# Causal score blocks packed into 192 columns an image, with odd chunks' token halves swapped on the partitions

**Profile.** How to read it: one execution, slowest core, us unless ns; L and a number is a source line. 1 busy time by engine, 2 the same in 40 slices (tenths; PEclk the granted TensorE clock), 3 DMA queues, 4 the chain that set the end, 5 groups by cost and what they waited for, 6 DMA issues and landing times.

```text
span 624.5 us, 21817 instructions
## 1 busy us (share of the span) xinstructions
PE 538.3 (86%) x8872; PEld 426.3 (68%) x8872; DVE 500.8 (80%) x1072; ACT 337.9 (54%) x652; POOL 353.3 (57%) x251
## 2 busy tenths in 40 slices
PE   2993299999889989999889989999889989888685
PEld 1672278866767768866767768867767768776564
DVE  1452989969979979969989979969979979869776
ACT  4752335547558734547558734448568733236344
POOL 0000566788809635788808645787818545987500
PEclk9998579999999999999999999999999999889888
DMA  6424422001153532001152532001161320000006
GB/s 211 153 77 108 67 69 70 2 3 44 55 115 64 136 69 66 8 2 44 56 134 45 139 68 68 4 3 45 64 135 34 80 59 2 2 3 3 1 2 136
DMA packets 77671, 38.19 MB, mean 61 GB/s; under 512 B 69382, under 2 KB 76166, under 8 KB 76294
## 3 DMA queue, kind: packets, MB, share of 16 engines
q1 hardware_dynamic: 77314, 36.02, 21.9%
q10 hardware_dynamic: 260, 0.78, 0.4%
HBM read 20.02 MB, written 16.78 MB: 59 GB/s over the span
## 4 chain that ended last, share of the span: by engine, by line
PE 34%; DVE 25%; issue 19%; POOL 13%; ACT 3%; DMA 3%; SPq 1%; DVEq 0%; POOLq 0%; ACTq 0%
POOL st L494 5%; PE banks L1543 4%; PE pa L1275 4%; PE pa L1400 3%; POOL qk L526 3%; PE banks L1421 3%; POOL qk L525 3%; PE pa L1575 3%; DVE taps L840 3%; DVE qk L1143 3%; DVE terms L997 2%; PE banks L1456 2%; PE banks L1411 2%; PE banks L1361 2%; DVE st L810 2%
## 5 line engine op out<-in xcount | busy, mean ns | idle before, releaser
L494 POOL TENSOR_TENSOR st<-st,half 128x16 f32<-128x16 f32 x32 | 96.7, 3024 | 15.1 <-DVE st L812 14.3
L525 POOL TENSOR_TENSOR qk<-terms 128x256 f32<-128x256 f32 x64 | 47.8, 746 | 95.9 <-DVE terms L997 95.9
L733 ACT ACTIVATE terms<-banks,b1t 128x512 f32<-128x512 f32 x128 | 80.8, 683 | 34.9 <-PE banks L1543 34.8
L688 ACT ACTIVATE V<-pa 128x256 f32<-128x256 f32 x61 | 23.4, 383 | 118.0 <-DVE terms L997 118.0
L997 DVE TENSOR_TENSOR terms<-pa,trig 128x1024 f32<-128x1024 f32 x61 | 74.5, 1221 | 12.1 <-PE pa L1400 10.4
L1543 PE MATMUL banks<-xT,w1t 64*128 64x256 f32 x512 | 74.2, 410 | 1.3 <-issue 1.3
L489 POOL TENSOR_TENSOR xn<-X,st 128x1024 f32<-128x1024 f32 x19 | 36.2, 1903 | 66.4 <-DVE st L793 66.4
L1575 PE MATMUL pa<-w2t,terms 128*64 128x64 f32 x2048 | 72.8, 224 | 0.0
L1400 PE MATMUL pa<-wproj,xT 64*128 64x192 f32 x488 | 58.4, 358 | 14.2 <-ACT V L688 12.5
L1575 PEld LDWEIGHTS pa<-w2t,terms 128*64 128x64 f32 x2048 | 70.0, 140 | 0.0
L840 DVE TENSOR_TENSOR taps<-banks,cst 126x320 f32<-126x320 f32 (+1 forms) x104 | 45.4, 478 | 19.6 <-PE banks L1361 19.5
(11 more groups left out here) (178 smaller groups left out, 1170.9 us busy)
## 6 DMA issues: line engine op xcount, KB each, us to landing
X<-h_scratch SPq DMA_DIRECT2D x32, 256.0 KB, 4.8
out_dram<-yraw SPq DMA_DIRECT2D x32, 256.0 KB
h_scratch<-strip SPq DMA_DIRECT2D x48, 160.0 KB, 1.8
sq<-in_x_dram SPq DMA_DIRECT2D x7, 1024.0 KB, 5.5
trig<-in_position_tables_dram SPq DMA_DIRECT2D x2, 1024.0 KB, 6.6
yraw<-in_x_dram SPq DMA_DIRECT2D x1, 1024.0 KB, 8.0
cst<-in_small_constants_dram ACTq DMA_DIRECT2D x1, 759.5 KB
h_scratch<-strip SPq DMA_DIRECT2D x4, 128.0 KB, 1.7
```

The costliest lines, as they stand in the source:

```text
L494: nc.gpsimd.tensor_tensor(st[:, q, 4, :], st[:, q, 3, :], half[:, 0:2 * CQ], ALU.pow).then_inc(s_rstd, 1)
L525: nc.gpsimd.tensor_tensor(o[:, :, 0, :, :], a[:, :, 0, :, :], b[:, :, 1, :, :], ALU.subtract)
L733: nc.scalar.activation(hid[:, k % 2, h, :, :], ps[:, 2 * (k % 2):2 * (k % 2) + 2, 256 * h:256 * h + 256], ACT.Gelu_apprx_tanh, bias=b1t[:, ...
```

**Starting point.**

| | before |
|---|---|
| median of three runs | 625.93 us |
| profiled execution | 626.3 us, span 624.5 us |
| mean granted TensorE clock | 0.967 |
| PE (TensorE matmul) busy | 538.3 us, 86% |
| PEld (weight load, overlaps PE) | 426.3 us, 68% |
| DVE (VectorE) | 500.8 us, 80% |
| ACT (ScalarE) | 337.9 us, 54% |
| POOL (GpSimd) | 353.3 us, 57% |

**Computes.**

```python
def _reference_tuple_inner(x, W_Q, W_K, W_V):
    S = x.shape[1]
    D = get_D(GAMMA, S)          # GAMMA ** (n - m) where n >= m, else 0
    Q = xpos_rope(x @ W_Q, downscale=False)
    K = xpos_rope(x @ W_K, downscale=True)
    V = x @ W_V
    ret = jnp.einsum('bnd,bmd->bnm', Q, K) * D[None, :, :]
    out = jnp.einsum('bnm,bmv->bnv', ret, V)
    return (out, ret)

h = _L0_tok_ref(x, ...)                                       # involution
h = jnp.concatenate([cls_tok of every image, h], axis=1)
h = h + _L0_attn_ref(_layernorm(h, axis=-1), ...)             # retention
h = h + _L0_ffn_ref(_layernorm(h, axis=-1), ...)              # the routed half of the tokens
```

**Patch.** A chunk's two halves of 64 tokens change places on the partitions where the chunk is odd; the position tables, the router's tie mask, token loads and result stores follow. A load or store of a quarter of one image becomes three transfers, and the last pair's second image is stored from ScalarE's queue. With that, the three causal 64x64 blocks of each of a slot's two chunks (the fourth is zero) fit in 128 partitions by 192 columns an image. They are made by eight products of 64 keys, of 128 or 64 queries each, and the mask multiply reads 384 columns in place of 512. The output's products of key halves that are one causal block read 64 rows only, behind a new wait for the state products.

```diff
+            def by_halves(tokens, tile, q):
+                chunks = tokens.rearrange("(c l d) -> l c d", l=128, d=D)
+                lower, upper, cs = slice(0, 64), slice(64, 128), CQ * q
+                return ((chunks[:, cs:cs + CQ:2, :], tile[:, cs:cs + CQ:2, :]),
+                    (chunks[upper, cs + 1:cs + CQ:2, :], tile[lower, cs + 1:cs + CQ:2, :]),
+                    (chunks[lower, cs + 1:cs + CQ:2, :], tile[upper, cs + 1:cs + CQ:2, :]))
...
 load_tokens:
-                        sp.dma_start(X[:, u, cs, :], src[:, cs, :]).then_inc(s_xl[q], 16)
+                        for src, dst in by_halves(h_dram[pair(j) * 2 + u, :], X[:, u, :, :], q):
+                            sp.dma_start(dst, src).then_inc(s_xl[q], 16)
...
 store_result:
-                        sp.dma_start(dst[:, cs, :], yraw[:, u, cs, :]).then_inc(s_out, 16)
+                    for u in range(1 if is_last(j) else 2):
+                        for dst, src in by_halves(result_rows(j, u), yraw[:, u, :, :], q):
+                            sp.dma_start(dst, src).then_inc(s_out, 16)
...
 mask_scores:
-                nc.vector.tensor_tensor(RT[:, t % 2, :, :, :],
-                                        ps[:, 0:2, 0:256].rearrange("p u (c n) -> p u c n", c=2),
-                                        const("cmask").rearrange("p (c n) -> p c n", c=2).unsqueeze(1)
-                                        .broadcast_to([128, 2, 2, 128]),
+                nc.vector.tensor_tensor(RT[:, t % 2, :, :], ps[:, 0:2, 0:192],
+                                        const("cmask").unsqueeze(1).broadcast_to([128, 2, 192]),
                                         ALU.mult).then_inc(s_ret, 1)
...
 score:
-                for c in range(2):
+                for c, keys, queries, at0 in ((0, 0, slice(0, 128), 64), (0, 64, slice(64, 128), 128),
+                                              (1, 64, slice(0, 128), 0), (1, 0, slice(0, 64), 0)):
                     for u in range(2):
                         r = slice(64 * u, 64 * u + 64)
-                        last = mm(ps[:, u, 128 * c:128 * c + 128], QKT[r, t % QRING, c, 1, :],
-                                  QKT[r, t % QRING, c, 0, :], start=True, stop=True)
+                        last = mm(ps[keys:keys + 64, u, at0:at0 + queries.stop - queries.start],
+                                  QKT[r, t % QRING, c, 1, keys:keys + 64], QKT[r, t % QRING, c, 0, queries],
+                                  start=True, stop=True)
...
 output:
-                for c in range(2):
-                    for u in range(2):
-                        for hs in (slice(0, 64), slice(64, 128)):
-                            last = mm(retained[hs, u, c, :], RT[:, t % 2, u, c, hs],
-                                      V[:, t % VRING, c, 64 * u:64 * u + 64], start=False, stop=(c == 1))
+                lower, upper, both = slice(0, 64), slice(64, 128), slice(0, 128)
+                for blocks in (((0, upper, both, 128), (1, lower, both, 0)),
+                               ((0, lower, lower, 64), (1, upper, upper, 64))):
+                    if blocks[0][2] is lower:
+                        pe.wait_ge(s_fs, at(j, NSLOT, t + 1))
+                    for u, (c, hs, ks, at0) in itertools.product(range(2), blocks):
+                        last = mm(retained[hs, u, c, :], RT[ks, t % 2, u, at0:at0 + 64],
+                                  V[ks, t % VRING, c, 64 * u:64 * u + 64], start=False, stop=(ks is not both))
```

More of the change, by code:

```diff
@@ L1 @@
+import itertools
 from contextlib import ExitStack
@@ L43, in _layout @@
     at = 0
-    for name, n in (("ident", 128), ("cmask", 256), ("tri", 128), ("ones", 128), ("ymask", 64),
+    for name, n in (("ident", 128), ("cmask", 192), ("tri", 256), ("ones", 128), ("ymask", 64),
                     ("tmask", HS * WS), ("sel", 3 * PR * PC), ("blocks", 128),
@@ L65, in small_constants @@
     put("ident", 128, np.eye(128))
-    causal = (i[:, None] <= i[None, :]) * 1.0
-    put("cmask", 128, np.stack([causal * GAMMA ** -256.0, causal], axis=1))
-    put("tri", 128, (i[:, None] < i[None, :]) * 1.0)
+    causal = (i[:64, None] <= i[None, :64]) * 1.0
+    full, first = np.ones((64, 64)), GAMMA ** -256.0
+    put("cmask", 128, np.block([[causal, causal * first, full * first], [full, causal, causal * first]]))
+    before = (i[:, None] < i[None, :]) * 1.0
+    put("tri", 128, np.stack([before, np.roll(before, (64, 64), (0, 1))], axis=1))
     put("ones", 128, np.ones((128, 128)))
@@ L125, in position_tables @@
     for trig in (np.cos(ang), np.sin(ang)):
-        t = np.stack([trig * q, trig * k], axis=1)
-        out.append(t.reshape(NSLOT, 2, 128, 2, 32).transpose(2, 0, 3, 1, 4).reshape(128, CH, 64))
+        t = np.stack([trig * q, trig * k], axis=1).reshape(NSLOT, 2, 128, 2, 32)
+        t[:, 1] = np.roll(t[:, 1], 64, axis=1)
+        out.append(t.transpose(2, 0, 3, 1, 4).reshape(128, CH, 64))
     return np.ascontiguousarray(np.stack(out), dtype=np.float32)
@@ L175, in vit_tower @@
         ones_b = sb("ones_b", [128, 128], bf16)
-        tri_b = sb("tri_b", [128, 128], bf16)
+        tri_b = sb("tri_b", [128, 2, 128], bf16)
         half = sb("half", [128, 2 * CQ])
@@ L228, in vit_tower @@
         QKT = sb("QKT", [128, QRING, 2, 2, 128])
-        RT = scores[:, :, :].rearrange("p r (u c n) -> p r u c n", u=2, c=2)
+        RT = scores[:, :, 0:2 * 192].rearrange("p r (u n) -> p r u n", u=2)
         P = sb("P", [128, PRING, D])
@@ L290, in vit_tower @@
         s_sc, s_ret, s_o, s_h2 = sem("scores_done"), sem("ret_ready"), sem("retention_done"), sem("h2_ready")
+        s_fs = sem("states_read")
         s_prod, s_w = sem("router_products"), sem("router_sums")
@@ L300, in vit_tower @@
                     s_strd, s_sum, s_mean, s_cent, s_sq, s_ss, s_var, s_rstd, s_norm, s_base, s_xt, s_xte, s_qkv,
-                    s_rot, s_qk, s_v, s_tr, s_qkt, s_u, s_state, s_sc, s_ret, s_o, s_h2, s_prod, s_w, s_cmp, s_cnt,
+                    s_rot, s_qk, s_v, s_tr, s_qkt, s_u, s_state, s_sc, s_ret, s_fs, s_o, s_h2, s_prod, s_w, s_cmp, s_cnt,
                     s_chain, s_hid, s_gelu, s_y, s_yev, s_mul, s_fin, s_cls]
@@ L336, in asked_at_once, with result_rows @@
             return 2 ** BITS[n % NDIG] - 1 if n < 2 * NDIG else 1
+        def by_halves(tokens, tile, q):
[4 more added lines that the diff above has]
+                    (chunks[lower, cs + 1:cs + CQ:2, :], tile[upper, cs + 1:cs + CQ:2, :]))
+        def result_rows(j, u):
+            return out[pair(j) * 2 + u, 1:SEQ, :].rearrange("s d -> (s d)")
         def unit(n):
@@ L378, in vit_tower @@
         NORMS = 2 * LQ
-        NSTORED = 16 * (2 * LQ + 2)
+        NSTORED = 16 * (6 * LQ + 2)
         block = ctx.enter_context(nc.Block())
@@ L431, in load_tokens @@
                 for q in range(LQ):
-                    cs = slice(CQ * q, CQ * q + CQ)
                     for u in range(2):
-                        src = h_dram[bass.ds(pair(j) * 2 + u, 1), :].rearrange("a (c l d) -> l (a c) d", l=128, d=D)
-                        sp.dma_start(X[:, u, cs, :], src[:, cs, :]).then_inc(s_xl[q], 16)
+                        for src, dst in by_halves(h_dram[pair(j) * 2 + u, :], X[:, u, :, :], q):
+                            sp.dma_start(dst, src).then_inc(s_xl[q], 16)
             def store_result(j):
@@ L439, in store_result @@
                     sp.wait_ge(s_fin, at(j, LR, LR // LQ * (q + 1)))
-                    cs = slice(CQ * q, CQ * q + CQ)
-                    for u in range(2):
-                        dst = out[bass.ds(pair(j) * 2 + u, 1), 1:SEQ, :].rearrange("a (c l) d -> l (a c) d", l=128)
-                        sp.dma_start(dst[:, cs, :], yraw[:, u, cs, :]).then_inc(s_out, 16)
+                    for u in range(1 if is_last(j) else 2):
+                        for dst, src in by_halves(result_rows(j, u), yraw[:, u, :, :], q):
+                            sp.dma_start(dst, src).then_inc(s_out, 16)
             load_image((0, 0))
@@ L754, in ffn @@
                     act.dma_start(out[bass.ds(pair(j) * 2 + u, 1), 0, :], czz[:, D * u:D * u + D]).then_inc(s_out, 16)
+                if is_last(j):
+                    for q in range(LQ):
+                        act.wait_ge(s_fin, at(j, LR, LR // LQ * (q + 1)))
+                        for dst, src in by_halves(result_rows(j, 1), yraw[:, 1, :, :], q):
+                            act.dma_start(dst, src).then_inc(s_out, 16)
             act.dma_start(cst[:, :], consts).then_inc(s_cload, 16)
@@ L785, in ln_sum @@
                 if kind == 0:
-                    dve.wait_ge(s_xl[q], at(j, 32, 32))
+                    dve.wait_ge(s_xl[q], at(j, 96, 96))
                 else:
@@ L876, in _ @@
             nc.vector.tensor_copy(ones_b[:, :], const("ones"))
-            nc.vector.tensor_copy(tri_b[:, :], const("tri")).then_inc(s_setup, 1)
+            nc.vector.tensor_copy(tri_b[:, :, :].rearrange("p o l -> p (o l)"), const("tri")).then_inc(s_setup, 1)
             after(2)
@@ L1284, in count @@
```

(17 more changed lines are left out.)

**Predicted.** TensorE was taken to set the pace in the retention stage, with VectorE close behind. From 626 us, minus 3 for the mask multiply, minus 1 for the scores, plus 1 for the transfers gave 623 us, between 617.5 and 630.0.

**Outcome.** The kernel now needs 3.6% more time.

The changed kernel took 648.14 us (median of four runs, 644.68 to 650.06), against 624.80 us for the kernel before (median of four, 623.03 to 626.28). The ratio is 1.0359, with a 95% interval of 1.0327 to 1.0391: slower by about 23 us, and outside the range that was forecast. The profiled execution took 648.36 us with a span of 646.5 us and a mean granted clock of 0.948.

What follows compares the result with a forecast made beforehand.

Steps and rivals of the forecast that it cites:

- The transfers: Token loads and result stores, each cut from 8 to 24 an image pair: 1 us lost, first pair and end together.
- The end: Result stores at the kernel's end: no size of its own, only a share of the 1 us counted for cut transfers.
- The mask multiply: VectorE, retention stage: 0.135 us less, 64 times, 8.6 us; about a third, 3 us, counted as gain.
- The products: TensorE, retention stage: scores in 16 records of 64x64 tiles stay within about 0.05 us, 1 us gain; output no saving.
- The other side: TensorE: 64x64 score products not overlapping four at a time, 0.2 us more per slot, 637 us; slower by over 0.5%: 0.24.

**Why the prediction was wrong.**

The forecast was 623.0 us, between 617.5 and 630.0; the kernel took 648.14 us.

**The transfers: this step failed, and it is the main cause.** The prediction counted 1 us for cutting each token load and result store in three, "for the first pair and the end together", because the bytes are the same. The main cause of the loss is the token loads: with them alone put back to 8 whole transfers a pair, the changed kernel fell from 648.14 to 631.25 us; and with them alone cut into 24, the kernel before rose from 625.57 to 639.13 us. The queue's time goes by issues as well as by bytes: 24 issues of 64 or 128 KB took SyncE's queue 15.22 us in the first pair, where 8 of 256 KB took 7.66, while the busy share of the DMA engines, from the first issue to about the last landing, was 0.52 in place of 0.97.

The Trainium skill, "DMA: Bandwidth & Descriptors", section "Rules for kernel authors", says that two transfers to disjoint partition halves are no use, since both go over the same DMA engines, and asks for one 128-partition transfer. The trace agrees as far as the queue goes: with the loads alone cut, the two half-partition pieces of a quarter took 0.57 and 0.62 us to issue, and the piece with the bytes of both on 128 partitions about 0.60. That the halves share DMA engines no run here shows.

**Where it acts.** The second fault of that step was to count one pair only. The loads of pairs 1, 2 and 3 lie inside the feed-forward stage of the pair ahead, and looked hidden there. But VectorE's sums of the new tokens stand between two steps of the router in its program, and TensorE's counts and products wait for the router. The changed kernel's lag grew by 3.5, 4.8 and 5.3 us in these three stages, against 3.2 us at the first pair's load, of which half was made up later. In all, VectorE's wait for token loads went from 10.8 to 24.0 us. Behind such a wait the clock fell too. In the first pair's feed-forward stage VectorE waited 3.31 us, until 192.25 us, for the next pair's second quarter, and TensorE's next count for the router then came after 3.35 us of idle time, in place of 0.78. From 190.0 to 196.7 us TensorE was busy for 3.35 of 6.70 us, and from 196.7 to 200.0 us it was granted half of full speed, 1.2 GHz:

```profile
190.00:196.70 6.70, 3.35 (x70) 2.75 (x66) 4.18 (x12) 3.48 (x8) 3.16 (x3) 1.00 0.61 139
196.70:200.00 3.30, 3.30 (x44) 2.53 (x40) 3.16 (x8) 2.28 (x4) 3.22 (x2) 0.50 0.53 118
```

(The columns are the stretch in us, its length, busy us of PE, PEld, DVE, ACT and POOL with their instructions, then the granted clock, the DMA share and GB/s.) The same piece of work in the kernel before, from 186 to 196 us, ran at full clock, 2.4 GHz:

```profile
186.00:196.00 10.00, 9.22 (x186) 7.38 (x184) 8.60 (x21) 8.06 (x15) 7.64 (x4) 1.00 0.70 129
```

The clock was at half again for 3.4 and 6.8 us, from 340.0 and 483.4 us, in the next two of these stages; the kernel before had full clock in all three.

**The end: mis-sized.** The end had a share of that 1 us. With the stores put back as well, the kernel went from 631.25 to 628.01 us, so they cost 3.2 us by the medians. ScalarE's twelve issues stand behind its last eviction in program order and then take 7.86 us. The end behind VectorE's last instruction went from 4.22 to 8.57 us.

**The mask multiply: right in size, wrong in worth.** 8.6 us less on VectorE were forecast, and 681 - 549 = 132 ns, 64 times, make 8.5. A third of it was counted as gain. None of it showed: with loads and stores both put back to whole transfers, the packed scores alone gave a ratio of 1.0026 (0.9997 to 1.0055) to the kernel before. From the first to the last residual of a pair, the four retention stages took 51.7, 48.5, 48.5 and 52.8 us before and 51.7, 48.9, 48.9 and 51.9 after. In the stretch from 235 to 245 us of the kernel before, TensorE is busy for all of the 10.00 us, so time saved on VectorE is only idle time there. No run had the shorter multiply without the new products, so a small gain that the products took back can't be told from none.

**The products: small in sum, by errors that cancel.** The prediction counted 1 us of gain. It held that twice as many weight loads would eat up what 192 columns save over 256. In fact the scores did get shorter, 0.54 to 0.38 us from start to start. What took it back was the projection ahead of them (0.75 to 0.85) and the output, whose half-height products were forecast to cost nothing: 0.57 to 0.71 us. The step went from 3.12 to 3.16 us by the sum of the medians; over 64 slots that is an estimated 2 us of loss.

The starts of single records (medians over the steps) show where this time lies. The last record of the projection starts 0.60 us behind its first in both kernels, but the first score record follows 0.25 us later in place of 0.16; behind the last score record the state reads follow after 0.05 us in place of 0.17. So part of what the scores won and the projection lost is one gap that moved with the change of tile, from 64x128 to 64x64, to the front of the scores. In the output the records with 128 rows keep their pace. The first with 64 rows starts 0.15 us behind the last with 128, where 0.05 was usual, and the next pair comes 0.05 us late; the rest keep the old pace. So the output's loss lies at the change of tile height and not in half-height products as such.

The Trainium skill, "TensorEngine Tiling (Array Packing)", section "Theoretical Speedup", gives a small dimension of 64 up to twice the speed. The trace agrees with "up to": per slot the scores fell from 0.54 to 0.38 us, and the output, with 64 rows in half of its products, gained nothing.

**The other side was slower for another reason.** The prediction's way to a slow end was that the 64x64 score products would not overlap four at a time, 637 us (its parts on top of 623 make 637.8). They did overlap: the first four score records of a step start within 0.02 us. The time did end on the slow side, but by the transfers.

What stays open: the last pair's feed-forward stage, which loads no tokens, added 2.7 us to the lag (14.9 to 17.6). In it TensorE's mean granted clock was 0.85, against 0.92 before, with half clock for 10.2 us in one piece from 609.7 us. No run changed that by itself. The three steps from the changed kernel back to the kernel before are 16.9 us for the loads, 3.2 for the stores and 2.4 for what is left with the packed scores, which can't be told from nothing; as successive differences they make up the whole 22.6 us by construction. The loads cost 16.9 us in the changed kernel and 13.6 in the kernel before; with the loads put back alone the runs spread from 627.6 to 634.3 us, so these two may be the same. Of the output it was not tested whether the change of tile height or the new wait for the state products, which stands at the same place, makes it longer. The trace speaks against a late state: in one step the state reads had ended at 242.32 us, and the first 64-row product loaded its weights at 243.45.

**What to carry to other kernels.**

Count the issues of a transfer that is cut, not only its bytes: on one queue here each piece cost 0.5 to 0.7 us, so that a layout which needs three transfers for one must win more than that on the path. A transfer that seems hidden in another stage is on the path as soon as an engine that works in order has an instruction on it between two that others wait for. And when TensorE runs without a gap, a shorter VectorE operation buys nothing until TensorE's own step gets shorter.

**What was not expected of the hardware.**

Pieces of the same bytes and count differed by their shape: 0.52 us for an issue of whole chunks on all 128 partitions, 0.63 us where every piece took every other chunk and two of three had 64 partitions. Between 64 and 128 KB the size hardly mattered: after the first, the issues of whole chunks in the first pair took 0.47 to 0.51 us each, those of 128 KB and those of 64 KB alike. The whole loads of 256 KB took longer from issue to issue, up to 1.36 us.

A change of tile height inside one group of products was not free, though the weights' columns and the streamed columns stayed the same: sixteen records of the output took 0.57 us with 128 rows throughout, and 0.71 us with 64 rows in half of them, with the added time at the change (and at the new wait beside it) and none in the records behind.
